# Tail of a graph layer on one core: four neighbour rows summed in pairs on VectorE before TensorE turns them

### What does this kernel compute?

```python
def _lap_mul(A, x):
    d = 1.0 / jnp.sqrt(jnp.sum(A, axis=-1))
    return d[:, None] * (A @ (d[:, None] * x))
...
    z = _lap_mul(A, x) @ W1 + b1
    z = jax.nn.leaky_relu(z, negative_slope=0.1)
    ...                                   # d2: squared distances of all rows of z
    S = jnp.exp(-jnp.sqrt(d2 + 1e-10) / (2.0 * sigma))      # sigma = 1
    S = jnp.where(ranks < k, S, 0.0)                        # k = 4 nearest rows
    out = _lap_mul(S + A, x) @ W2 + b2
...
h = jnp.maximum(_layernorm(x, axis=-1), 0.0)
x = x + gnn(h, adj, ...)
```

### Which lines change?

ScalarE now multiplies only neighbour rows 0 and 2 by their weights. VectorE, in a new function after the two remainders of the same tile, multiplies rows 1 and 3 by their weights and adds them to rows 0 and 2. TensorE turns the two sums, and waits for VectorE instead of ScalarE.

```diff
             def scale_nbr(t):
                 act.wait_ge(nbr_loaded[t % NE], 64 * (t // NE) + 64)
-                for k in range(TOP):
+                for k in (0, 2):
                     last = act.activation(nbr[:, t % NE, k], nbr[:, t % NE, k], ACT.Copy, scale=S4[:, t, k:k + 1])
                 last.then_inc(nbr_scaled, 1)
...
+            def sum_nbr(t):
+                dve.wait_ge(nbr_scaled, t + 1)
+                for k in (0, 2):
+                    last = dve.scalar_tensor_tensor(
+                        out=nbr[:, t % NE, k], in0=nbr[:, t % NE, k + 1], scalar=S4[:, t, k + 1:k + 2],
+                        in1=nbr[:, t % NE, k], op0=ALU.mult, op1=ALU.add)
+                last.then_inc(nbr_summed, 1)
...
             for tn in range(NATIVE, TAIL):
                 low_half(tn, 0)
                 low_half(tn, 1)
+                for t in nbrs_at(tn):
+                    sum_nbr(t)
...
             def turn_nbr(t):
                 g = t // JT
-                pe.wait_ge(nbr_scaled, t + 1)
+                pe.wait_ge(nbr_summed, t + 1)
                 nbrs_after = turn_place[JT * g + JT - 1] >= OWN * g + OWN - 1
-                for k in range(TOP):
+                for k in (0, 2):
                     last = pe.matmul(tail_bank[g % BK][:, (t % JT) * P:(t % JT + 1) * P], nbr[:, t % NE, k],
                                      ident[:, :], start=False,
-                                     stop=nbrs_after and t % JT == JT - 1 and k == TOP - 1, is_transpose=True)
+                                     stop=nbrs_after and t % JT == JT - 1 and k == 2, is_transpose=True)
                 last.then_inc(nbr_turned, 1)
```

More of the change, by code:

```diff
@@ L237, in gnn_kernel @@
         nbr_scaled = sem("nbr_scaled")
+        nbr_summed = sem("nbr_summed")
         nbr_turned = sem("nbr_turned")
```

### What did one profiled run look like?

One profiled execution on the slowest core, in us unless ns is written; L12 is line 12 of the kernel. 1 busy time (PEld: TensorE's weight loads), 2 busy tenths in 40 slices (PEclk: granted clock), 3 DMA queues, 4 the chain that ended last, 5 costly groups with the idle time before them and its releaser, 6 DMA issues. The chain is left out here.

```text
span 2858.9 us, 30044 instructions
## 1 busy us (share of the span) xinstructions
PE 2594.7 (91%) x10592; PEld 1800.5 (63%) x10592; DVE 2510.4 (88%) x1516; ACT 1539.5 (54%) x2292; POOL 936.5 (33%) x759
## 2 busy tenths in 40 slices
PE   1467899999999988898999999999999989999998
PEld 1234444444677766566777676777777757778887
DVE  7899999876788887999999999999999997788886
ACT  1211200001777766445666666666666647778886
POOL 0000000000000001002455555555555507888873
PEclk9678899999999999988999999999999999999999
DMA  9999999988798883001333333333233359999997
GB/s 402 421 421 419 422 418 418 382 338 296 280 340 329 325 302 137 14 0 57 105 123 109 115 114 117 107 107 128 100 125 102 118 174 378 374 367 395 399 393 271
DMA packets 152198, 710.66 MB, mean 249 GB/s; under 512 B 20688, under 2 KB 21072, under 8 KB 83440
## 3 DMA queue, kind: packets, MB, share of 16 engines
q1 hardware_dynamic: 137088, 671.15, 61.4%
q0 software_dynamic: 13264, 33.20, 3.4%
q10 hardware_dynamic: 1696, 4.39, 0.4%
HBM read 696.01 MB, written 12.60 MB: 248 GB/s over the span
## 5 line engine op out<-in xcount | busy, mean ns | idle before, releaser
L583 ACT ACTIVATE v<-zz 128x1024 f32<-128x1024 f32 x512 | 524.4, 1027 | 440.0 <-PE zz L1240 396.2
L766 POOL TENSOR_TENSOR itL<-ringS,itH 128x512 fp32r<-128x512 f32 x384 | 494.0, 1294 | 344.1 <-ACT itH L601 342.5
L1003 DVE MAX8 top<-v 128x8 f32<-128x8192 f32 x64 | 555.8, 8684 | 7.5 <-ACT v L583 7.4
L1009 DVE FIND_INDEX8 idx<-top,v 128x8 uint32<-128x8192 f32 x64 | 555.9, 8685 | 0.0
L1062 DVE TENSOR_TENSOR tL<-ringT,tH 128x1024 fp32r<-128x1024 f32 x300 | 370.8, 1275 | 95.2 <-ACT tH L659 90.8
L1238 PE MATMUL zz<-zTH 128*128 128x512 f32 x1024 | 436.2, 426 | 0.0
L1240 PE MATMUL zz<-zTH,zTL 128*128 128x512 f32 x1024 | 407.7, 398 | 0.0
L1239 PE MATMUL zz<-zTL,zTH 128*128 128x512 f32 x1024 | 405.5, 396 | 0.0
L829 POOL DMA_INDIRECT nbr<-hs_dram,I x256 | 343.6, 1342 | 92.2 <-issue 81.7
L927 DVE TENSOR_TENSOR sL<-v,sH 128x1024 fp32r<-128x1024 f32 x240 | 288.0, 1223 | 75.6 <-ACT sH L521 69.0
L659 ACT ACTIVATE tH<-ringT 128x1024 fp32r<-128x1024 f32 x300 | 309.8, 1055 | 81.1 <-PE ab L1305 32.3
(11 more groups left out here) (153 smaller groups left out, 3757.8 us busy)
## 6 DMA issues: line engine op xcount, KB each, us to landing
v<-adj_in SPq DMA_DIRECT2D x240, 1024.0 KB, 6.2
ringT<-adj_in SPq DMA_DIRECT2D x160, 1024.0 KB, 7.4
ring<-adj_in SPq DMA_DIRECT2D x120, 1024.0 KB, 14.7
ringS<-adj_in SPq DMA_DIRECT2D x384, 256.0 KB, 3.1
own_tile<-adj_in SPq DMA_DIRECT2D x16, 1024.0 KB, 11.3
v<-x_in ACTq DMA_DIRECT2D x8, 512.0 KB, 8.3
h_dram<-v POOLq DMA_DIRECT2D x8, 512.0 KB, 8.3
xr<-x_in SPq DMA_DIRECT2D x16, 256.0 KB, 6.1
```

The lines of the kernel that those rows point to most:

```text
L583: act.activation(v[:, (t % 2) * N + p * ZP:(t % 2) * N + (p + 1) * ZP], zz[(t * NP + n) % 3][:, :], ACT.Copy).then_inc(v_copied, 1)
L766: pool.tensor_tensor(itL[:, i % HL], ringS[:, i % RS], itH[:, i % HL].bitcast(F32), ALU.subtract).then_inc(lo_ready, 1)
L1003: dve.max(top8[:, t % BLK], v[:, (t % 2) * N:(t % 2 + 1) * N]).then_inc(maxed, 1)
L1009: dve.max_index(idx8[:, t % BLK], top8[:, t % BLK], v[:, (t % 2) * N:(t % 2 + 1) * N]).then_inc(top_found, 1)
```

### How long did it take before?

| | |
|---|---|
| time, median of 3 runs | 2867.9 us (2858.12 to 2868.42) |
| profiled execution: its time, its span | 2860.76 us, 2858.9 us |
| busy in the span: TensorE matmul, VectorE, ScalarE, GpSimd | 2594.7 (91%), 2510.4 (88%), 1539.5 (54%), 936.5 us (33%) |
| DMA over the span | 710.66 MB, mean 249 GB/s |
| mean granted TensorE clock | 0.963 of full speed |

### Did it help?

The kernel now needs 0.99% more time.

| | before | after |
|---|---|---|
| time, median of 5 runs each | 2867.9 us (2858.12 to 2872.32) | 2895.72 us (2884.85 to 2900.7) |
| ratio, 95% interval | | 1.0099 (1.0071 to 1.0127) |
| profiled execution: its time, its span | | 2900.7 us, 2898.8 us |

The account below looks back on a forecast made before the run. GpSimd's gathers, beside full DMA, were taken to bound the tail. Of TensorE's 19 us saved, only about 5 us of the gathers' 10.4 us wait for turns might come through: 2863 us, between 2848 and 2886.

Parts of the forecast that it names:

- what bounds the tail: In the tail, GpSimd's gather list is the likeliest limit on neighbour rows; gathers span 448 us, only 10.4 us waiting for buffers.
- the at most 19 us of turns saved: On TensorE in the tail, the change removes half of 37.6 us of turns, about 19 us at most.
- the change leaves it as it is: GpSimd's list in the tail, 343.6 us of gathering and most of 92.2 us before them issue, is unaffected by the change.
- The strongest other side: In the tail, VectorE at 97%, in order between ScalarE and TensorE, becomes pacer: about 24 us more, 2892 us; slower 0.20.
- its 43 us in full: VectorE's 128 added operations in the tail, at 340 ns each about 43 us, all showing in the time if VectorE paces.

### Why was the prediction wrong?

**The outcome.** Forecast were 2863 us, 2848 to 2886, most likely no change; measured were 2895.72 us, 1.0099 (1.0071 to 1.0127) of before.

**The main cause.** VectorE's 128 added operations lengthen GpSimd's gathers, on whose list the tail's end hangs; with such operations alone added, the kernel was some 18 us slower, two thirds of the change's 28. In the profiles 256 gathers go from 343.6 to 385.3 us, and the last one starts 42 us later. With the second input of VectorE's remainder moved from SBUF to PSUM (the remainder's values are then left out), and nothing else touched, every gather takes 0.95 to 1.14 us, and the kernels without and with the change take 2846.44 and 2842.39 us: the cost is gone. Between these two the intervals against the kernel before overlap; both then wait for loads above all, which could hide a small cost elsewhere.

**Right: what bounds the tail.** The prediction took GpSimd's gathers as the limit of the neighbour rows and said that a faster TensorE would only meet them. (GpSimd was busy for 41.07 of 50 us in its row; its list was full because most of the rest are the 0.30 us between two gathers.) With ScalarE's scaling and TensorE's turns halved, and VectorE left as it was, the kernel took 2863.66 us, 0.9996 of before (0.9976 to 1.0015): of the at most 19 us of turns saved, no gain shows.

**Wrong: "the change leaves it as it is", said of GpSimd's list.** This is the step that failed. The time of a gather was taken as GpSimd's own, but its mean of 1342 ns stood over a median of 994 ns and a maximum of 7408 ns in the same row. Against a floor of 951 ns, 100 us of the 343.6 us were holding by VectorE, and the change, which puts work on VectorE, raised that to 142 us. With only such work added, on constants, waited for by no other engine and waiting for no gather, the kernel took 2885.23 us, 1.0064 of before (1.0041 to 1.0087), and its gathers 361.4 us. The gathers over 2.1 us went from 7 to 21 there, and to 26 with the whole change.

How it comes about is read from the traces. Every gather over 1.1 us, 105 before and 105 after, ends 0.82 to 0.86 us after the end of a remainder. Most are held for no more than about one remainder and take 2.0 us or less, even where the next remainder follows at once. The long holds, through up to six remainders, begin mostly at the first remainder that follows short VectorE operations without a pause: in the kernel before all 7 gathers over 2.1 us, behind the operations that form the output, and with the change 21 of 26, 9 behind those and 12 behind the new sums. The sums thus make new places where a long hold can begin. Unbroken stretches of remainders alone do not: with VectorE's wait for the scaled rows added alone, stretches of four went from 19 to 32 (34 with the change; pauses under 0.1 us), and the time stayed at 0.9992. That long holds begin behind short operations is a count from the traces; it was not tried by itself, and why it is so stays open.

The Trainium skill, page "SBUF — State Buffer", section "Who interferes with whom", has the rule for this: a VectorE instruction with two SBUF inputs contends with a GpSimd instruction that reads SBUF, by a read interface that the two share. By that rule a gather whose indices lie in SBUF is held by the remainder and not by one whose second input is in PSUM. The trace agrees: 1342 ns a gather with two SBUF inputs, 953 ns with one. The same section tells of a probe in which a tensor_tensor did not stall a DMA. Here, with gathers that GpSimd issues from indices in SBUF, it did, and the measurement decides.

**The strongest other side had the number and not the reason.** The prediction gave 2892 us for the case that VectorE, 97% busy, becomes the pacer, with its 43 us in full against the 19 us saved. The added operations took 46.4 us, near the forecast, but VectorE did not fill: it was busy for 330.21 of 400 us after, 331.66 before. Its wait for the scaled rows, added alone, gave 0.9992 (0.9974 to 1.001). That 2892 us lies near the measured time is luck.

**Open.** The added work alone explains about 18 of 28 us. With the wait for scaled rows added to it, VectorE waited 49.2 us for them, and the kernel took 1.0058 of before (1.0036 to 1.0081), no more. The other 10 us may come from turns that now wait for VectorE's sums (TensorE waited 35.0 us for them, 6.9 us for scaled rows before); this was not isolated, and the intervals of 1.0064 and 1.0099 overlap. A lower clock goes with these waits: between 2367 and 2850 us TensorE was granted 1.2 GHz, the lower of its two levels, for 44 us in the profile after, each time soon after it had waited 1.9 to 4.3 us for a sum; it was 17 us before and 21 us with the added work alone. The 24 us more than with the added work alone are, at half speed, worth up to 12 us of TensorE's work, an estimate. But with the turns and the scaling halved alone the lower level lasted 27 us and cost nothing, so it is not shown that the clock makes the rest.

### What carries over to other kernels?

A mean far above the median in a group's row is a sign that something holds these instructions; find what before taking their engine's time as fixed. Before work is put on VectorE beside gathers that GpSimd issues, look for gathers that end a fixed time after VectorE's operations: there, work on VectorE can lengthen GpSimd's list. Look also at what directly follows the new operations: here most of the long holds began there. If GpSimd's list bounds the stage, relief of TensorE brings little: here none showed.

### What did the runs show of the hardware?

- Issuing a gather of 128 rows of 512 bytes takes GpSimd 0.95 us, with 0.30 us to the next; with VectorE's remainders reading two SBUF tiles the worst took 7.4 us before and 7.1 us after, with one of them in PSUM 1.04 and 1.14 us.
- A held gather ends 0.82 to 0.86 us after the end of a remainder (all 105 over 1.1 us before, all 105 after). Between remainders that follow each other without a pause it is sometimes let go (84 of the 105 before) and sometimes not (4.76 us, through four in a row).
- The sums, which also read two SBUF tiles but last 0.35 us, were not seen to hold a gather: of 33 that began during one, none took over 1.1 us. The long holds began at the remainder behind them.
- The holding goes both ways: GpSimd's addition of a bias lengthened VectorE's remainders, up to 3.06 us before; with one input in PSUM none took over 1.23 us.
